# Attention inside a fused attention and gated-expert kernel: the longest probability tile of each step turned by VectorE blocks and transfers instead of by TensorE

## Chip, cores and metric

One core of one Trainium2 chip. The metric is the device time of one launch in microseconds (us). The kernel before takes 591.6 us, the median of three runs (590.75 to 592.96).

## What is computed

x holds 2 sequences of 1024 tokens of width 128. A layernorm, causal attention with 16 heads of width 64 and rotary positions, an output projection, and the sum with x; then a second layernorm and a layer of 8 experts whose tokens are kept only where an expert isn't over its capacity.

```python
qkv = jnp.einsum('btd,ed->bte', x, qkv_w)
q, k, v = to_heads(q), to_heads(k), to_heads(v)
q = q * cos + _rotate_half(q) * sin
k = k * cos + _rotate_half(k) * sin
scores = jnp.einsum('bhqd,bhkd->bhqk', q, k) * scale
scores = jnp.where(causal[None, None], scores, -jnp.inf)
attn = jax.nn.softmax(scores, axis=-1)
out = jnp.einsum('bhqk,bhkd->bhqd', attn, v)
return jnp.einsum('bte,de->btd', out, out_w)
```

## The kernel before

**Steps.** The attention is 16 steps: 8 pairs of heads by 2 sequences. In the order lists and in the functions, b is the step (its parity says which sequence), c the half of the 1024 queries (0 or 1), j the block of 128 queries in that half (0 to 3), h the head of the pair. Query block (c, j) sees 4c + j + 1 blocks of 128 keys, so (1, 3) is the longest tile: 8 key blocks, 1024 columns for each of the two heads.

**One step.** J0 to J3 project queries and keys of both halves (three matmuls of 512 columns each) into the banks of ring_ps; ScalarE copies them to qk (L562); SyncE swaps halves of heads through transfers into qk_swap (L399), 256 KB each, four a step; GpSimd makes the rotary sum in six passes of 1024 columns (L483, L493), three for each half. V0 and V1 project the values (L917). Scj are the scores (L935): one or two matmuls a head, each into s_ps. VectorE takes the masked maximum of each head and moves the scores to probs (L727, L728), ScalarE makes the exponentials and their sums (L581). Tcjx turn a probability tile: TensorE transposes its 128x128 blocks against the identity into one bank of ring_ps (L948), up to four blocks an item, and VectorE (L736) or ScalarE (L588) copies the bank to pt. A tile of (1, 3) has four such items: T130 to T133, 16 transposes and four copies of 512 columns. Pc0, Pc2, ... multiply v by pt into o_ps (L965), two key blocks an item; ScalarE copies o_ps to o_t (L593); Yc multiplies by the output weights (L980); VectorE adds to y (L750).

**Instructions.** Every fp32 matmul except a transpose stands in the profile as two MATMUL instructions: values are 24 matmuls a step and 48 records. The values of half 1 are 16 matmuls with 512 columns for key blocks 0 to 4 and 384, 256 and 128 for blocks 5 to 7, for each of two heads: 6656 columns in all. Those of half 0 are 8 matmuls and 2560 columns.

**Order.** What each engine does in one frame of its loop is written out by hand in PE_ORDER, DVE_ORDER and ACT_ORDER; an item with "+" belongs to the next step, one with "-" to the step before. A frame of 16 is one step; a partial frame stands ahead of them (only items of step 0 with "+"), and one behind (only items with "-"). SyncE has its order in the function pair. All engines run in order, and wait on counting semaphores. The ring of three banks is handed from use to use in PE's order (bank_free). o_ps is one bank for both halves: values of one half wait until ScalarE has copied those of the other (o_ready). The scores of half 1 use all of s_ps, those of half 0 one half of it, so each scores item waits for VectorE's maxima of the items that had its banks (last_on_scores).

Of the kernel before, what the change touches and what calls it, by code (L numbers as in the profile page):

```python
# [35 lines left out]
CHUNKS = {0: [(0, 2), (2, 4)], 1: [(0, 2), (2, 4), (4, 6), (6, 8)]}  # L36


def items(text):
# [94 lines left out]

def attention_moe_kernel(nc, x, qkv_wT, out_wT, gate_wT, w1T, b1T, w2T, b2, cos, sin, ident_in, mask_in, lower_in, out):
# [13 lines left out]
    with ExitStack() as ctx:  # L149
# [231 lines left out]
        def _(sp):  # L381
# [11 lines left out]
            def swap(p, b):  # L393


                for hf in range(2):
                    sp.wait_ge(qkv_ready, at(4, p, b, max(ACT_J_RANK[2 * hf,], ACT_J_RANK[2 * hf + 1,])))
                    for a in range(2):
                        sp.dma_start(qk_swap[a::2, hf, :, :], qk[1 - a::2, hf, :, :]).then_inc(swapped[hf], 16)  # L399

            def pair(p, first, last):
                if not last:

                    sp.wait_ge(w_split, p + 1)
                    sp.dma_start(w_qk[:, :], qkv_wT[:, bass.ds(p * 384 + 384, 256)]).then_inc(load_w, 16)
                swap(p, 1)
                if not first:

                    sp.wait_ge(y_done[1], at(1, p, -1, 1))
                    sp.dma_start(w_out[:, :], out_wT[bass.ds(p * P, P), :]).then_inc(load_o, 16)  # L410
                if not last:
                    swap(p, 2)

                    sp.wait_ge(v_done, at(2, p, 1, 2))
                    sp.dma_start(w_v[:, :], qkv_wT[:, bass.ds(p * 384 + 640, 128)]).then_inc(load_v, 16)
# [224 lines left out]
        def _(dve):  # L640
# [467 lines left out]
```

## Time and profile before

| what | value |
|---|---|
| median of three runs | 591.6 us |
| the profiled execution | 593.47 us, span 591.7 us |
| TensorE (PE) busy | 547.1 us, 92% |
| VectorE (DVE) busy | 415.4 us, 70% |
| ScalarE (ACT) busy | 337.9 us, 57% |
| GpSimd (POOL) busy | 253.2 us, 43% |
| granted clock, mean | 0.963 |

A row of a timeline gives the start and the length in us, the engine, the line and how many instructions it merges. A matmul's end is modelled and the next one starts ahead of it, so the cost of a group is read from its start to the start of the next group. A row of a group gives busy time and mean ns of one, and behind the bar the idle time just ahead of them. The granted clock (PEclk) is 1.00 at 2.4 GHz.

### The profile page before, as it was taken

The page shows a single profiled execution, that of the slowest core. Times are in us where ns is not written, and L with a number is a line of the kernel's source. Part 1 is how long each engine was busy: PE and PEld are TensorE (multiplying, and loading weights), DVE is VectorE, ACT ScalarE, POOL GpSimd, SP SyncE. Part 2 cuts the span into 40 slices and gives each one's busy share as a digit, 9 for nine tenths or more (in the row PEclk, how much of TensorE's full clock was granted, in tenths as well). Part 3 has the DMA queues.
Part 4 walks back from the last instruction along what each step waited for, and adds up shares of the span by engine and source line. Part 5 has one row for each costly group of instructions (what it writes and reads, how often), then busy time and mean ns, then how long its engine had stood idle before and what let it go on. Part 6 is the DMA issues. An engine that isn't in the chain of part 4 may idle for free.

```text
span 591.7 us, 11954 instructions
## 1 busy us (share of the span) xinstructions
PE 547.1 (92%) x3714; PEld 348.8 (59%) x3714; DVE 415.4 (70%) x1399; ACT 337.9 (57%) x768; POOL 253.2 (43%) x149
## 2 busy tenths in 40 slices
PE   2577999999999999999999999999999999989782
PEld 1344657575766666575757666565757676656542
DVE  5845677678677777776786777677767767776557
ACT  1256666566656656665666566566666664656210
POOL 2709090825345270908164452809082633600434
PEclk9768999999999999999999999999999999999885
DMA  5200000101010101001010101010010101000010
GB/s 171 80 35 37 37 37 13 72 7 72 15 71 1 62 13 49 35 4 71 13 71 4 71 0 65 19 40 35 13 71 4 71 5 73 1 4 1 2 46 26
DMA packets 13638, 22.47 MB, mean 38 GB/s; under 512 B 1840, under 2 KB 9264, under 8 KB 13616
## 3 DMA queue, kind: packets, MB, share of 16 engines
q1 hardware_dynamic: 12752, 20.98, 9.7%
q10 hardware_dynamic: 864, 1.22, 0.6%
q8 instruction: 12, 0.20, 0.1%
q14 instruction: 10, 0.08, 0.0%
HBM read 4.36 MB, written 1.05 MB: 9 GB/s over the span
## 4 chain that ended last, share of the span: by engine, by line
PE 87%; DVE 4%; POOL 3%; issue 2%; ACT 2%; DMA 1%; POOLq 0%; DVEq 0%; ACTq 0%
PE s_ps L935 23%; PE ring_ps L948 23%; PE o_ps L965 22%; PE ring_ps L917 6%; PE ring_ps L980 6%; PE ring_ps L908 3%; PE ring_ps L909 2%; PE ring_ps L910 2%; ACT p_head L581 1%; DVE stats L646 1%; DVE y L750 1%; POOL r L460 1%; DMA y<-in_x 1%; DVE pt L736 0%; POOL p_head L477 0%
## 5 line engine op out<-in xcount | busy, mean ns | idle before, releaser
L581 ACT ACTIVATE p_head<-p_head,neg_max 128x384 f32<-128x384 f32 (+7 forms) x256 | 195.5, 768 | 51.1 <-DVE neg_max L728 51.0
L728 DVE CUSTOM_DVE_ANT_0 p_head<-s_ps,mask 128x384 f32<-128x384 f32 (+7 forms) x256 | 187.5, 754 | 32.9 <-issue 32.9
L483 POOL TENSOR_TENSOR qk<-qk,cos_s 128x1024 f32<-128x1024 f32 x30 | 71.4, 2379 | 260.6 <-DMA qk_swap<-qk 260.6
L935 PE MATMUL s_ps<-qk_r 64*128 64x512 f32 (+3 forms) x768 | 158.1, 524 | 7.9 <-DVE neg_max L728 5.9
L948 PE MATMUL ring_ps<-ident,p_head 128*128 128x128 f32 x1152 | 154.0, 278 | 4.9 <-DVE pt L736 2.7
L948 PEld LDWEIGHTS ring_ps<-ident,p_head 128*128 128x128 f32 x1152 | 126.1, 141 | 41.9 <-issue 29.3
L736 DVE COPY pt<-ring_ps 128x512 f32<-128x512 f32 (+2 forms) x208 | 121.1, 614 | 36.4 <-PE ring_ps L948 35.4
L965 PE MATMUL o_ps<-pt,v 128*64 128x512 f32 (+3 forms) x768 | 133.0, 496 | 0.0
L588 ACT ACTIVATE pt<-ring_ps 128x512 f32<-128x512 f32 (+1 forms) x112 | 64.3, 582 | 94.6 <-PE ring_ps L948 94.6
L935 PEld LDWEIGHTS s_ps<-qk_r 64*128 64x128 f32 x768 | 67.2, 191 | 64.9 <-issue 53.5
L965 PEld LDWEIGHTS o_ps<-pt,v 128*64 128x64 f32 x768 | 52.7, 138 | 79.8 <-issue 68.9
L750 DVE SCALAR_TENSOR_TENSOR y<-ring_ps,inv_sum,y 128x128 f32<-128x128 f32 x256 | 72.2, 345 | 13.5 <-PE ring_ps L980 10.3
L493 POOL TENSOR_TENSOR qk_r<-qk,qk_swap 128x1024 f32<-128x1024 f32 x30 | 71.2, 2374 | 2.5
L727 DVE MEMSET scored<- 128x1 f32 x256 | 15.1, 59 | 81.1 <-PE s_ps L935 80.9
L483 POOL TENSOR_TENSOR qk_swap<-qk_swap,sin_s 128x1024 f32<-128x1024 f32 x30 | 70.6, 2355 | 0.0
L562 ACT ACTIVATE qk<-ring_ps 128x512 f32<-128x512 f32 x64 | 38.3, 598 | 20.7 <-PE ring_ps L910 17.4
L581 ACT ACTIVATION_READ_ACCUMULATOR p_head<-p_head,neg_max 128x1 f32 x256 | 49.2, 192 | 0.0
L570 ACT ACTIVATE v<-ring_ps 128x512 f32<-128x512 f32 x32 | 19.1, 597 | 38.8 <-PE ring_ps L917 38.8
L980 PEld LDWEIGHTS ring_ps<-w_out,o_t 64*128 64x128 f32 x512 | 33.6, 192 | 9.8 <-issue 8.5
L980 PE MATMUL ring_ps<-w_out,o_t 64*128 64x128 f32 x512 | 36.5, 282 | 0.8 <-issue 0.8
L917 PE MATMUL ring_ps<-w_v,xnT 128*128 128x128 f32 x256 | 37.0, 287 | 0.0
L908 PE MATMUL ring_ps<-xnT_hi,w_hi 128*128 128x512 f32 x64 | 30.8, 482 | 5.0 <-DVE xnT_lo L719 4.0
(89 smaller groups left out, 281.0 us busy)
## 6 DMA issues: line engine op xcount, KB each, us to landing
qk_swap<-qk SPq DMA_DIRECT2D x64, 256.0 KB, 2.4
y<-in_x SPq DMA_DIRECT2D x4, 256.0 KB, 7.0
w_qk<-in_qkv_wT SPq DMA_DIRECT2D x8, 128.0 KB, 2.1
out_y<-y SPq DMA_DIRECT2D x1, 1024.0 KB, 5.1
cos_s<-in_cos ACTq DMA_DIRECT2D x1, 512.0 KB, 4.5
sin_s<-in_sin ACTq DMA_DIRECT2D x1, 512.0 KB, 5.7
w_v<-in_qkv_wT SPq DMA_DIRECT2D x8, 64.0 KB, 1.8
w_out<-in_out_wT SPq DMA_DIRECT2D x8, 64.0 KB, 1.9
```

The source lines that it names most:

```text
L483: pool.tensor_tensor(dst[:, hf, :, :], dst[:, hf, :, :], rotary(tab, hf), ALU.mult).then_inc(rope_part, 1)
L493: pool.tensor_tensor(qk_r[:, b % 2, hf, :, :], qk[:, hf, :, :], qk_swap[:, hf, :, :], ALU.add).then_inc(rope_ready, 1)
L581: nc.scalar.activation(rows, rows, ACT.Exp, scale=-1.0, bias=neg_max[:, n:n + 1], accum_out=row_sum[:, b % 2, c, h, j:j + 1]).then_inc(pro ...
L588: nc.scalar.activation(out_rows, in_rows, ACT.Copy).then_inc(pt_act[c], 1)
L728: nc.vector.tensor_tensor_reduce(probs[c][h][:, p_off(c, j):p_off(c, j) + w], s_bank(c, j, h)[:, 0:w], mask[:, 8 * P - w:8 * P], -1.0, 3.4 ...
L736: nc.vector.tensor_copy(out_rows, in_rows).then_inc(pt_dve[c], 1)
L750: ins = nc.vector.scalar_tensor_tensor(out=rows, in0=bank(PE_ITEM["Y", c] + (h,))[:, j * P:(j + 1) * P], scalar=inv_sum[:, c, h, j:j + 1], ...
L917: mm = nc.tensor.matmul(bank(PE_ITEM["V", hf])[:, t * P:(t + 1) * P], xnT[:, col:col + P], w_v[:, :], start=True, stop=True)
L935: mm = nc.tensor.matmul(s_bank(c, j, h)[:, 512 * hf:512 * hf + width], qk_r[rows, b % 2, c, 0, j * P:(j + 1) * P], qk_r[rows, b % 2, hf, 1 ...
L948: mm = nc.tensor.transpose(bank(item)[:, n * P:(n + 1) * P], probs[c][h][:, o:o + P], ident[:, :])
L965: mm = nc.tensor.matmul(o_ps[64 * h:64 * h + 64, first_col:512], v[:, b % 2, ki, 64 * h:64 * h + 64], pt[c][:, h, ki, first_col:512], star ...
L980: mm = nc.tensor.matmul(bank(item + (h,))[:, j * P:(j + 1) * P], o_t[rows, c, j * P:(j + 1) * P], w_out[rows, :], start=True, stop=True)
```

## The change

The tile (1, 3) is no longer turned on TensorE. VectorE turns it in 32x32 blocks (flip: one instruction of 1024 columns for each head, SBUF to SBUF, into by_block), SyncE regroups the blocks with sixteen transfers of 64 KB (regroup, four for each X item: 32 partitions, 2 KB of each), and a new item Q13 multiplies them by the values: 16 matmuls of 128 columns into the last quarter of o_ps. T130 to T133 and P16 are gone; P10 to P14 now cover only the first three query blocks: 14 matmuls and 4608 columns. The order lists of PE, DVE and ACT are new throughout, and SyncE has one of its own. In it the regrouping stands behind the two swaps of the next step and the load of w_qk, and ahead of the loads of w_v and w_out.

```diff
+BLOCK_TURNED = (3,)
+WIDE = 4 - len(BLOCK_TURNED)
+CHUNKS = {0: [(0, 2), (2, 4)], 1: [(0, 2), (2, 4), (4, 4 + WIDE)]}
...
 PE_ORDER = items("""
-    S12 T111- T120- J0+ J1+ T031 T112- J3+ S11 T101- T102- J2+ T020 T132- T131- S13 Y0- P10- P12-
-    P14- P16- S10 T021 T110 T010 T130 T000 S02+ S03+ T123 T121 T030 V0 T133 T100 V1 T122 S00+ Y1-
-    S01+ P00 P02
+    T122- T111- T120- J1+ J0+ J2+ T021 T121- S10 T000 T020 T100- J3+ T010 T030 S12 Y0- P10- P12-
+    P14- S00+ S01+ V0+ T101 T123 T031 S03+ S02+ Y1- P00 P02 S13+ V1+ T112 T110 T102 Q13 S11+
 """)
 
 DVE_ORDER = items("""
-    T010 T000 S020+ T123 T121 T030 S021+ T133 S031+ S030+ S001+ S010+ S011+ S000+ Y10- Y11- T111
-    S120+ S121+ T031+ T112 S110+ T102 S111+ T020+ T132 S131+ T131 S130+ Y01 Y00 S101+ S100+
+    S010+ S011+ S000+ T101 S001+ T123 T031 S030+ S020+ S021+ S031+ Y10- Y11- S130+ S131+ T112 T102
+    T110 Q130+ S111+ S110+ Q131+ T021+ T121 T000+ S101+ S100+ T010+ S120+ Y01 S121+ Y00
 """)
 
 ACT_ORDER = items("""
-    S001 S031 S111- S011 S010 T120- J0+ J1+ S120 J3+ S000 T101- J2+ S021 P0- S131 S121 S130 S030
-    S110 T021 T110 P1- T130 S101 S100 V0 T100 V1 S020+ T122
+    T122- T111- T120- J1+ J0+ J2+ S010 S110 T020 T100- J3+ T030 S031 S101 S121 S100 V0+ P1- S120
+    S000+ S021+ S111 S020+ S001+ P0 V1+ S030+ S130+ S131+ S011+
+""")
+
+SP_ORDER = items("""
+    W0+ W1+ A0 X30 X31 X32 X33 A1 A2
 """)
...
-        pt = [sb(f"pt{c}", [P, 2, 4 * c + 4, 512]) for c in range(2)]
+        pt = [sb("pt0", [P, 2, 4, 512]), sb("pt1", [P, 2, 4 + WIDE, WIDE * P])]
+        by_block = {j: sb(f"by_block{j}", [P, 4, 2, 5 + j, 32]) for j in BLOCK_TURNED}
+        regrouped = {j: sb(f"regrouped{j}", [P, 4, 2, 5 + j, 32]) for j in BLOCK_TURNED}
...
+            def swap(p, b, hf):
+
+                sp.wait_ge(qkv_ready, at(4, p, b, max(ACT_J_RANK[2 * hf,], ACT_J_RANK[2 * hf + 1,])))
+                for a in range(2):
+                    sp.dma_start(qk_swap[a::2, hf, :, :], qk[1 - a::2, hf, :, :]).then_inc(swapped[hf], 16)
+
+            def regroup(p, b, j, keys):
+
+                if keys == 0:
+                    await_step(sp, pv_done[1], PV_EACH[1], p, b - 1, PV_RANK[1, "Q", j])
+                    sp.wait_ge(blocks_turned[j], at(2, p, b, 2))
+                for queries in range(4):
+                    sp.dma_start(regrouped[j][32 * keys:32 * keys + 32, queries, :, :, :],
+                                 by_block[j][32 * queries:32 * queries + 32, keys, :, :, :]).then_inc(blocks_moved[j], 16)
...
+            def flip(p, b, j, h):
+                await_step(dve, blocks_moved[j], 256, p, b - 1, 256)
+                dve.wait_ge(probs_ready[1], at(8, p, b, EXP_RANK[1, j, h]))
+                nc.vector.transpose(by_block[j][:, :, h, :, :].rearrange("p i k q -> p k i q"),
+                                    probs[1][h][:, p_off(1, j):p_off(1, j + 1)]).then_inc(blocks_turned[j], 1)
...
+            def open_values(p, b, c, rank):
+                if rank == 1:
+                    await_step(pe, o_ready[1 - c], 1, p, b if c else b - 1, 1)
+                    pe.wait_ge(v_ready, at(2, p, b, max(ACT_V_RANK[hf,] for hf in range(c + 1))))
+
+            def block_values(p, b, j):
+                open_values(p, b, 1, PV_RANK[1, "Q", j])
+                pe.wait_ge(blocks_moved[j], at(256, p, b, 256))
+                for ki in range(5 + j):
+                    for h in HEADS:
+                        mm = nc.tensor.matmul(o_ps[64 * h:64 * h + 64, j * P:(j + 1) * P],
+                                              v[:, b % 2, ki, 64 * h:64 * h + 64],
+                                              regrouped[j][:, :, h, ki, :], start=(ki == 0), stop=(ki == 4 + j),
+                                              skip_group_check=True)
+                mm.then_inc(pv_done[1], 1)
...
+                cols = WIDE * P if c else 512
                 for ki in range(*CHUNKS[c][n]):
                     first_col = max(0, ki - 4 * c) * P
                     for h in HEADS:
-                        mm = nc.tensor.matmul(o_ps[64 * h:64 * h + 64, first_col:512],
+                        mm = nc.tensor.matmul(o_ps[64 * h:64 * h + 64, first_col:cols],
                                               v[:, b % 2, ki, 64 * h:64 * h + 64],
-                                              pt[c][:, h, ki, first_col:512], start=(ki == 0), stop=(ki == 4 * c + 3),
+                                              pt[c][:, h, ki, first_col:cols], start=(ki == 0),
+                                              stop=(ki == CHUNKS[c][-1][1] - 1),
                                               skip_group_check=True)
```

## Rows read from the trace of the kernel before

**Rows 1.** The page: busy time of each engine, and the clock that was granted.

```profile
PE 547.1 (92%) x3714; PEld 348.8 (59%) x3714; DVE 415.4 (70%) x1399; ACT 337.9 (57%) x768; POOL 253.2 (43%) x149
...
PEclk9768999999999999999999999999999999999885
```

**Rows 2.** Busy time by stretch: length, then busy us (records) of each engine, PEclk, DMA.

```profile
core 0: us, PE busy (x) PEld busy (x) DVE busy (x) ACT busy (x) POOL busy (x), PEclk, DMA share, GB/s
...
188.60:221.20 32.60, 32.60 (x231) 20.93 (x231) 23.41 (x80) 20.57 (x47) 14.10 (x6) 1.00 0.09 34
...
560.00:592.00 32.00, 18.09 (x109) 11.45 (x106) 19.91 (x72) 3.51 (x8) 14.34 (x21) 0.66 0.12 34
```

**Rows 3.** Timeline of PE in one step: start, length, line, shapes, records merged.

```profile
306.34 5.81 PE L965 MATMUL o_ps<-pt,v 128*64 128x512 f32 x32
312.07 1.35 PE L935 MATMUL s_ps<-qk_r 64*128 64x512 f32 x8
313.36 2.11 PE L948 MATMUL ring_ps<-ident,p_head 128*128 128x128 f32 x17
315.40 1.77 PE L935 MATMUL s_ps<-qk_r 64*128 64x384 f32 x8
...
323.76 2.37 PE L965 MATMUL o_ps<-pt,v 128*64 128x512 f32 x16
326.06 1.77 PE L935 MATMUL s_ps<-qk_r 64*128 64x512 f32 x8
```

**Rows 4.** The page: the chain that ended last by line, and groups of two lines.

```profile
PE s_ps L935 23%; PE ring_ps L948 23%; PE o_ps L965 22%; PE ring_ps L917 6%; PE ring_ps L980 6%; PE ring_ps L908 3%; PE ring_ps L909 2%; PE ring_ps L910 2%; ACT p_head L581 1%; DVE stats L646 1%; DVE y L750 1%; POOL r L460 1%; DMA y<-in_x 1%; DVE pt L736 0%; POOL p_head L477 0%
...
L948 PE MATMUL ring_ps<-ident,p_head 128*128 128x128 f32 x1152 | 154.0, 278 | 4.9 <-DVE pt L736 2.7
...
L588 ACT ACTIVATE pt<-ring_ps 128x512 f32<-128x512 f32 (+1 forms) x112 | 64.3, 582 | 94.6 <-PE ring_ps L948 94.6
```

**Rows 5.** Groups by line and shape: busy us, mean ns of one, idle before.

```profile
L965 PE MATMUL o_ps<-pt,v 128*64 128x128 f32 x128 | 12.4, 273 | 0.0
...
L736 DVE COPY pt<-ring_ps 128x512 f32<-128x512 f32 x128 | 86.3, 685 | 24.3 <-PE ring_ps L948 23.3
...
L728 DVE CUSTOM_DVE_ANT_0 p_head<-s_ps,mask 128x1024 f32<-128x1024 f32 x32 | 39.0, 1222 | 1.6 <-issue 1.6
...
L779 DVE TENSOR_TENSOR qk_r<-qk,cos_s 128x1024 f32<-128x1024 f32 x2 | 2.4, 1221 | 0.0
```

**Rows 6.** Timeline of DVE and of POOL in the prologue, 25 to 30 us.

```profile
26.56 2.80 DVE L788 TENSOR_TENSOR qk_r<-qk_r,qk_swap 128x1024 f32<-128x1024 f32 x1
...
25.38 2.90 POOL L477 TENSOR_TENSOR p_head<-p_head,rstd 128x1024 f32<-128x1024 f32 x1
```

**Rows 7.** Swaps: the page's DMA issues (KB, us to landing), then their SyncE issue (ns).

```profile
qk_swap<-qk SPq DMA_DIRECT2D x64, 256.0 KB, 2.4
...
L399 SPq DMA_DIRECT2D qk_swap<-qk x6: 465/533/600, 298.3 to 331.4; - x6
```

**Rows 8.** Timeline of SyncE and of POOL around one swap and one rotary sum.

```profile
298.27 5.75 SPq L399 DMA_DIRECT2D qk_swap<-qk  x4
...
301.23 2.38 POOL L483 TENSOR_TENSOR qk<-qk,cos_s 128x1024 f32<-128x1024 f32 x1 [18.29 <-DMA qk_swap<-qk]
...
308.32 2.38 POOL L483 TENSOR_TENSOR qk<-qk,cos_s 128x1024 f32<-128x1024 f32 x1
```

**Rows 9.** Busy time by stretch while two swaps of 256 KB move: last two are DMA share, GB/s.

```profile
304.00:304.50 0.50, 0.50 (x6) 0.20 (x3) 0.20 (x1) 0.00 (x0) 0.50 (x1) 1.00 0.97 385
304.50:305.00 0.50, 0.50 (x6) 0.27 (x4) 0.00 (x0) 0.00 (x0) 0.50 (x1) 1.00 1.01 402
305.00:305.50 0.50, 0.50 (x8) 0.27 (x6) 0.00 (x0) 0.00 (x0) 0.50 (x1) 1.00 0.67 262
```

**Rows 10.** Timeline of PE at both ends of the kernel.

```profile
34.58 3.36 PE L935 MATMUL s_ps<-qk_r 64*128 64x512 f32 x8 [1.16 <-issue]
...
521.84 1.77 PE L935 MATMUL s_ps<-qk_r 64*128 64x512 f32 x8
...
561.03 7.92 PE L965 MATMUL o_ps<-pt,v 128*64 128x512 f32 x32
```

More of the change, by code:

```diff
@@ L82 @@
 MAX_RANK = ranks(DVE_ORDER, "S")
+FLIP_RANK = {}
+for _j in BLOCK_TURNED:
+    _own = sorted((-i[1], n, i[4]) for n, i in enumerate(DVE_ORDER) if i[0] == "Q" and i[3] == _j)
+    FLIP_RANK.update({(_j, h): n + 1 for n, (_, _, h) in enumerate(_own)})
 EXP_RANK = ranks(ACT_ORDER, "S")
@@ L88 @@
 Y_RANK = ranks(DVE_ORDER, "Y")
-T_EACH = [sum(len(parts_of(c, j)) for j in range(4)) for c in range(2)]
+PV_RANK = {}
+for _c in range(2):
+    _own = sorted((-i[1], n, (i[0], *i[3:])) for n, i in enumerate(PE_ORDER) if i[0] in ("P", "Q") and i[2] == _c)
+    PV_RANK.update({(_c, *key): n + 1 for n, (_, _, key) in enumerate(_own)})
+PV_EACH = [sum(key[0] == c for key in PV_RANK) for c in range(2)]
+T_EACH = [sum(key[0] == c for key in T_RANK) for c in range(2)]
 DVE_T_EACH = [sum(key[0] == c for key in DVE_T_RANK) for c in range(2)]
@@ L127, in placed @@
     return out
-PE_EXTRA = {"first": placed("S03+: XT2 XT3", "P02: XD0"), "over": placed("P16-: GT0 GT1", "Y1-: GL0 GT2 GL1")}
-ACT_EXTRA = {"first": placed("V1: XC2 XC3"), "over": placed("P1-: GC0 GC1 GC2")}
-DVE_EXTRA = {"first": placed("S021+: XR1 XL2", "S030+: XL3"), "last": placed("Y11-: GN0", "Y00: GN1")}
+def placed(*texts):
+    out = {}
+    for text in texts:
+        anchor, rest = text.split(":")
+        out[items(anchor)[0]] = [(word[:2], 0, int(word[2:])) for word in rest.split()]
+    return out
+PE_EXTRA = {"first": placed("S01+: XT2 XT3", "V0+: XD0"), "over": placed("P14-: GT0 GT1", "Y1-: GL0 GT2 GL1")}
+ACT_EXTRA = {"first": placed("S100: XC2 XC3"), "over": placed("P1-: GC0 GC1 GC2")}
+DVE_EXTRA = {"first": placed("S000+: XR1", "S001+: XL2 XL3"), "last": placed("Y11-: GN0", "Y00: GN1")}
 def attention_moe_kernel(nc, x, qkv_wT, out_wT, gate_wT, w1T, b1T, w2T, b2, cos, sin, ident_in, mask_in, lower_in, out):
@@ L391, in _ @@
             sp.dma_start(w_out[:, :], out_wT[0:P, :]).then_inc(load_o, 16)
[L393 to L415, printed above, removed]
@@ new lines, in load_weights @@
+            def load_weights(p, b, kind):
+                if b % 2:
+                    return
+                own = p + b // 2 if b // 2 else p
+                nxt = own + 1
+                if kind == 0 and not (isinstance(nxt, int) and nxt == PAIRS):
+                    sp.wait_ge(w_split, p + (b // 2 + 1))
+                    sp.dma_start(w_qk[:, :], qkv_wT[:, bass.ds(p * 384 + (384 * (b // 2) + 384), 256)]).then_inc(load_w, 16)
+                elif kind == 1 and not (isinstance(nxt, int) and nxt == PAIRS):
+                    sp.wait_ge(v_done, at(2, p, b, 4))
+                    sp.dma_start(w_v[:, :], qkv_wT[:, bass.ds(p * 384 + (384 * (b // 2) + 640), 128)]).then_inc(load_v, 16)
+                elif kind == 2 and not (isinstance(own, int) and own == 0):
+                    sp.wait_ge(y_done[1], at(1, p, b, 0))
+                    sp.dma_start(w_out[:, :], out_wT[bass.ds(p * P + b // 2 * P, P), :]).then_inc(load_o, 16)
@@ L424, in _, with step @@
+            def step(p, b, item):
+                b = b + item[1]
+                if item[0] == "W":
+                    swap(p, b, item[2])
+                elif item[0] == "X":
+                    regroup(p, b, *item[2:])
+                elif item[0] == "A":
+                    load_weights(p, b, item[2])
+            run(sp, SP_ORDER, step, {})
             for c in range(2):
@@ L722, in maxes @@
                 w = KEY_BLOCKS[c, j] * P
-                last = max(T_RANK[c, j, x] for x, part in enumerate(parts_of(c, j)) if part[0] <= h < part[1])
-                await_step(dve, pt_ready[c], T_EACH[c], p, b - 1, last)
+                if c == 1 and j in BLOCK_TURNED:
+                    await_step(dve, blocks_turned[j], 2, p, b - 1, FLIP_RANK[j, h])
+                else:
+                    last = max(T_RANK[c, j, x] for x, part in enumerate(parts_of(c, j)) if part[0] <= h < part[1])
+                    await_step(dve, pt_ready[c], T_EACH[c], p, b - 1, last)
                 dve.wait_ge(scores_ready[c], at(4, p, b, S_RANK[c, j]))
@@ L758, in step @@
                     maxes(p, b, *item[2:])
+                elif item[0] == "Q":
+                    flip(p, b, *item[3:])
                 elif item[0] == "T":
```

30 lines of the change are left out of this document (16 added, 14 removed).

## The prediction

> **What bounds the kernel now.** First the page: PE is busy 92% of the span and its clock stands at 9 tenths or more in all but the first slices and the end [rows 1]. Next the table by stretch: in the middle PE is busy 32.60 of 32.60 us, DVE 23.4, ACT 20.6 and POOL 14.1 [rows 2]. The scores (1, 2) open a step; from one such start (326.06) to that six steps on (521.84) are 195.78 us, so a step takes 32.63 us [rows 3, 10], and all of it is TensorE's. The chain that ended last says the same: PE's lines add up to 87%, with 23% for the transposes, 23% for the scores and 22% for the values [rows 4]. "Busy" could hide waits, but the transposes have 4.9 us of idle time ahead of 1152 records [rows 4], nearly all of it outside the steady part. So a step gets shorter by what is taken from TensorE, until another queue is late.
>
> **What is removed from TensorE.** Sixteen transposes a step. One costs 2.04 / 17 = 0.120 us by starts (313.36 to 315.40) [rows 3]; the chain gives 0.23 x 591.7 / 1152 = 0.118, the busy time 154.0 / 1152 = 0.134 [rows 4]. I take 0.118, the share on the path: 1.89 us a step, 30.2 in all 16, and 34.2 by the dearest row. Fp32 values are priced by columns: those of half 1 take 5.73 us for 6656 columns (306.34 to 312.07), 0.861 ns a column. P10 to P14 keep 4608 columns: 3.97 us, 1.76 less.
>
> **What is added to TensorE.** Q13: 16 matmuls of 128 columns. Nothing of that narrow shape runs in such a row before, so it is bounded. From below: the rate of half 1, 0.110 us each. From above: the busy time of the 128-column values, 2 x 12.4 / 128 = 0.194 [rows 5]. Between: half 0 takes 2.30 us for 2560 columns in 8 matmuls (323.76 to 326.06), half 1 5.73 for 6656 in 16 [rows 3]. Two equations give 0.736 ns a column and 0.052 us a matmul, hence 0.146 for one of 128. That reads off narrow ones, so I take it: 2.34, rounded up to 2.4 us for moving data in runs of 32 columns. The values net +0.64 us a step (0.0 to +1.35), +10.2 us in all (0 to +21.6). TensorE: -1.89 + 0.64 = -1.25 us a step, a step of 31.4 us.
>
> **VectorE.** It loses three copies of 512 columns, 86.3 / 128 = 0.674 us each: -2.02. It gains two flips of 1024 columns. No row shows a block transpose. Rows of 1024 columns take 1.22 us, from PSUM and from SBUF [rows 5]; one took 2.80, beside a POOL instruction that read SBUF [rows 6]. Below 1.1 it can't well go: 1.22 is what all plain ones take. I take 1.2 and keep 2.8. VectorE then has 23.4 - 2.0 + 2.4 = 23.8 us (27.0 with 2.8) of 31.4: it isn't the bound by load, only its places matter (below). The Trainium skill (VectorE: DVE Perf Modes, "The three transpose paths") puts a 128x128 turn in bf16 at 311 ns on VectorE and 390 on TensorE; an estimate from it is 8 x 0.311 = 2.5 us a flip. No run here shows which holds, and the walk below takes both. ScalarE loses one copy of 512, 0.6 us [rows 4].
>
> **SyncE and transfers.** Sixteen transfers a step more, 1 MB, as much as the four swaps. A swap transfer costs SyncE 0.53 us of issue and lands 2.4 us later [rows 7]; while two of them move, the engines carry 385 to 402 GB/s [rows 9], so 1 MB is 2.7 us of data. Two in one pair overlap: the first was issued at 298.27 and POOL, which waits for both, began at 301.23 [rows 8], 2.96 us and not 4.8. Price: 16 x 0.53 = 8.5 us of issue, and 2.4 to land.
>
> **The walk through one new frame** (adding PE_ORDER's items at the prices above; scores about 0.9 ns a column, a projection 0.78 us, an engine 0.2 us after its releaser; 0 is the start of T122-).
> - J0 ends at 3.0, its copy on ScalarE at 3.85, plus 2.96 to POOL's start, plus 7.09 for three passes (301.23 to 308.32 [rows 8]): rotary half 0 at 13.9. S00+ stands at 15.2. Slack 1.3.
> - J3's copy ends at 8.45, two issues and w_qk bring SyncE to 9.9. The flips of this step were made in the frame before, so the regroup starts: 9.9 + 8.5 + 2.4 = 20.8. Q13 stands at 27.5. Slack 6.7. Queued behind on SyncE: w_v (waits for V1+ at 26.3, needed a frame later) and w_out, neither urgent; the next swap is wanted at 3.85 of the next frame.
> - S13+ ends at 25.3, VectorE: two maxima of 1.22, T112, T102, T110 to 29.7, flip 0. Then S111, S110 (S11+ ends at 31.4), flip 1, T021, T121, T000, S101, S100, and only then TensorE's S12 at 8.5 of the next frame, for it needs the banks of S10. With a flip of F us this chain reaches 34.8 + 2F against 31.4 + 8.5 = 39.9: the flips are covered up to F = 2.6. At 1.2 what is last is T000's transposes (6.0 plus 0.2, then 2.1 us of VectorE): S12 may start at 8.3 to 8.5. No slack to speak of.
> - Q13 needs half 0 copied out of o_ps: P02 ends at 23.5, ScalarE at about 25.5. Slack 2.
> So every added piece has a cover, and the narrowest is S12's. If a cover is gone, the cost is that distance, each step.
>
> **Ends.** The first frame starts 34.6 us in, the last values of half 1 begin at 561.03 [rows 10], and there the clock is 0.66 and PE half idle [rows 2]. S13 and S11 of step 0 and both V move into the prologue, and leave the tail; the last values are a third shorter, but frame 0 has little to put between J0+ and S00+ and may wait 3 us for the rotary sum. I take 0, with -6 to +4.
>
> **Sum.** Profiled execution 593.5 us; 16 x (-1.89 + 0.64) = -20.0; everything else 0: 573.5. The median of the three runs is 1.9 lower, so 571.6, and with something for S12's missing slack **572 us**.
>
> **The rivals.**
> - *Flips take the place of the transposes* (VectorE the wait). Speaks for it: two flips lie in the chain to S12. Against: VectorE has 8 us free, and POOL isn't working on SBUF where the flips stand. Above F = 2.6 every us costs 2 us a step: at 2.8 it is 0.4 x 16 = 6, so 578. The gain of 1.25 is gone at F = 3.2; beyond that the kernel is **slower than before**, at 3.5 by some 9 us, 601. Chance 0.07 for the mild form, 0.03 for the one on the other side.
> - *The sixteen transfers don't overlap.* The path from J3 to Q13 holds 16 transfers of d us: late from d = 0.95, slower than before from 1.03. One after another at 2.4 would be 38.4 us and Q13 at 50.7: 23 us a step, about 940 us. [rows 8] speaks against it, at two transfers; that these move 32 partitions to 32 others, no row shows. The Trainium skill (DMA: Bandwidth & Descriptors, "Rules for kernel authors") speaks against this change too: join small transfers, since under 64 KB one pays mostly overhead. The overhead here is latency with 6.7 us of room. Chance 0.03.
> - *TensorE waits instead.* Six of eight scores items wait for VectorE's maxima with under 1 us of room by my walk. If two of them come 0.5 us late each step, 16 us go: 588, within or near no change. For it: in the steady part nothing waits now, so no row tells what latencies do. Against: the old order, in which every scores item waits for maxima in the same way, loses nothing in mid-kernel [rows 2]. Chance 0.08.
> - *Narrow matmuls are dear*: 0.194 each, +0.7 us a step, 583. Chance 0.08.
> - *Better than forecast*: Q13 at 0.110 (-10) or a shorter tail (-6): 557 to 565. Chance 0.06.
> - *No change of kind*: that TensorE keeps its load isn't open; the 16 transposes are gone from its list.
>
> **How the numbers follow.** The forecast, 565 to 578, has 0.65. The range 563 to 583 leaves out the slower cases (0.06), most of the waiting case and the ends of the last two. About 0.5% (3 us) is what a measurement of this kernel can tell from no change. Faster by more: forecast, mild flips, narrow matmuls, better, half of the waiting case: 0.90. Within: 0.04. Slower: 0.06.
>
> **What would show it.** A step of 31.4 us between like items in mid-kernel, PE still busy all of it, with 56 transposes and 76 value records (48 before); Q13 at 2.4 us from start to start; flips of 1.2 us; the sixteenth transfer landed some 7 us ahead of Q13. The prediction is wrong if PE shows idle time ahead of S12 or S00 (VectorE, rotary sum), or ahead of Q13 (transfers), or if Q13 takes over 3 us.

## The result and the profile after

The changed kernel takes 559.3 us, the median of four runs (557.9 to 561.1), against 591.3 us before: ratio 0.946, 95% interval 0.942 to 0.949. That is 32 us less where 20 were forecast, and 4 us below the range. The direction came as predicted, and so did the mechanism, less work on the engine that is the bound; the size didn't.

The page of the changed kernel, to be held against [rows 1, 4]:

```profile
PE 513.7 (92%) x3906; PEld 349.2 (63%) x3906; DVE 421.2 (76%) x1383; ACT 330.4 (59%) x752; POOL 252.3 (45%) x149
...
PE s_ps L992 25%; PE ring_ps L1005 18%; PE o_ps L1037 17%; PE ring_ps L974 6%; PE o_ps L1019 5%; PE ring_ps L1053 5%; PE ring_ps L965 3%; PE ring_ps L967 2%; PE ring_ps L966 2%; DVE stats L690 1%; DVE y L803 1%; POOL r L504 1%; DMA y<-in_x 1%; ACT p_head L625 1%; POOL p_head L521 0%
...
L1005 PE MATMUL ring_ps<-ident,p_head 128*128 128x128 f32 x896 | 120.3, 278 | 2.4 <-DVE pt L783 1.9
...
L788 DVE STREAM_TRANSPOSE by_block<-p_head 128x1024 f32<-128x1024 f32 x32 | 39.6, 1238 | 1.1 <-ACT p_head L625 1.1
...
regrouped<-by_block SPq DMA_DIRECT2D x256, 64.0 KB, 2.0
```

TensorE's busy time falls by 33.4 us, from 547.1 to 513.7, and the span by 35.1 (556.6 against 591.7 in the profiled executions). A flip is 1.24 us, a regrouping transfer lands after 2.0 us. Part of the 35.1 us is the clock and not the kernel: the two profiled executions differ in the prologue, where PE's granted clock (the figure third from the end) was at the lower level, 0.50, for most of 10 us before and not after. In other launches of either kernel time and mean clock go together: the kernel before took 589.9 to 590.6 us with 0.976 and 593.2 to 594.2 with 0.960 to 0.965, the changed kernel 557.9 and 558.5 with 0.976 and 0.980, 560.0 and 561.1 with 0.968 and 0.964. So the whole is better taken from the medians, 32.1 us. Before, then after:

```profile
30.00:40.00 10.00, 6.75 (x20) 3.51 (x19) 5.77 (x25) 4.35 (x14) 0.00 (x0) 0.52 0.00 0
...
30.00:40.00 10.00, 6.47 (x31) 3.57 (x29) 6.14 (x22) 4.86 (x15) 0.00 (x0) 1.00 0.00 0
```

The table by stretch (columns as in [rows 2]) says that TensorE is still the only bound in mid-kernel:

```profile
300.00:400.00 100.00, 100.00 (x789) 67.95 (x787) 77.73 (x266) 65.22 (x149) 52.02 (x26) 1.00 0.27 75
```

One step of PE's timeline, for [rows 3]; the groups are again priced from start to start:

```profile
303.13 1.51 PE L1005 MATMUL ring_ps<-ident,p_head 128*128 128x128 f32 x11
304.57 1.77 PE L992 MATMUL s_ps<-qk_r 64*128 64x512 f32 x8
...
312.38 1.29 PE L1005 MATMUL ring_ps<-ident,p_head 128*128 128x128 f32 x10
313.60 1.97 PE L1019 MATMUL o_ps<-regrouped,v 128*64 128x128 f32 x32
315.50 1.56 PE L992 MATMUL s_ps<-qk_r 64*128 64x512 f32 x8
316.99 1.53 PE L1005 MATMUL ring_ps<-ident,p_head 128*128 128x128 f32 x12
318.41 0.49 PE L965 MATMUL ring_ps<-xnT_hi,w_hi 128*128 128x512 f32 x1
...
327.94 4.09 PE L1037 MATMUL o_ps<-pt,v 128*64 128x384 f32 x28
331.96 0.38 PE L992 MATMUL s_ps<-qk_r 64*128 64x128 f32 x2
```

Q13 runs from 313.60 to 315.50: 1.90 us, 0.119 for each of its 16 narrow matmuls. P10 to P14 take 327.94 to 331.96, 4.02 us. Together the values of half 1 cost 5.92 us against 5.73 before: +0.19 a step, not +0.64. Where Q13 ends nothing waits. SyncE's timeline of the same step:

```profile
290.04 5.58 SPq L430 DMA_DIRECT2D qk_swap<-qk  x4
295.92 0.35 SPq L449 DMA_DIRECT2D w_qk<-in_qkv_wT  x1
296.47 10.09 SPq L438 DMA_DIRECT2D regrouped<-by_block  x16
312.73 0.34 SPq L452 DMA_DIRECT2D w_v<-in_qkv_wT  x1
...
320.72 5.58 SPq L430 DMA_DIRECT2D qk_swap<-qk  x4
```

From swap to swap a step is 30.68 us. Before, the steps in mid-kernel take 32.57 and 32.63 us in turn, 32.60 on average. The sixteen transfers are issued in 10.1 us, the last lands near 308.5, and Q13 starts at 313.6: about 5 us of room.

The two ends of the kernel, to be held against [rows 10]:

```profile
48.23 1.77 PE L992 MATMUL s_ps<-qk_r 64*128 64x512 f32 x8
54.06 1.65 PE L992 MATMUL s_ps<-qk_r 64*128 64x128 f32 x8 [4.06 <-POOL qk_r L537]
...
508.26 1.77 PE L992 MATMUL s_ps<-qk_r 64*128 64x512 f32 x8
```

The scores (1, 2) of the first frame start 13.6 us later than before (48.23 against 34.58), and after those of the last frame (508.26) only 48.3 us are left, against 69.9. The 15 steps between take 460.0 us against 487.3. These rows, too, hold the slower prologue of the execution before.

### The profile page after: what moved, and what is told of

It reads as the page before. It is cut to its first block, busy times and chain, and to the rows that moved or that the text cites. A ratio compares the mean times of both kernels' runs of the same rounds, so it can differ in the third digit from the quotient of the medians.

```text
span 556.6 us, 12501 instructions
## 1 busy us (share of the span) xinstructions
PE 513.7 (92%) x3906; PEld 349.2 (63%) x3906; DVE 421.2 (76%) x1383; ACT 330.4 (59%) x752; POOL 252.3 (45%) x149
## 3 DMA queue, kind: packets, MB, share of 16 engines
q10 hardware_dynamic: 864, 1.22, 0.6%
## 4 chain that ended last, share of the span: by engine, by line
PE 85%; POOL 5%; DVE 5%; ACT 2%; issue 2%; DMA 1%; SPq 0%; POOLq 0%; DVEq 0%; ACTq 0%
PE s_ps L992 25%; PE ring_ps L1005 18%; PE o_ps L1037 17%; PE ring_ps L974 6%; PE o_ps L1019 5%; PE ring_ps L1053 5%; PE ring_ps L965 3%; PE ring_ps L967 2%; PE ring_ps L966 2%; DVE stats L690 1%; DVE y L803 1%; POOL r L504 1%; DMA y<-in_x 1%; ACT p_head L625 1%; POOL p_head L521 0%
## 5 line engine op out<-in xcount | busy, mean ns | idle before, releaser
L625 ACT ACTIVATE p_head<-p_head,neg_max 128x128 f32<-128x128 f32 (+7 forms) x256 | 195.1, 766 | 78.8 <-DVE neg_max L775 78.8
L775 DVE CUSTOM_DVE_ANT_0 p_head<-s_ps,mask 128x256 f32<-128x256 f32 (+7 forms) x256 | 184.7, 754 | 41.0 <-issue 40.9
L992 PE MATMUL s_ps<-qk_r 64*128 64x512 f32 (+3 forms) x768 | 151.7, 514 | 8.3 <-POOL qk_r L537 4.1
L1005 PE MATMUL ring_ps<-ident,p_head 128*128 128x128 f32 x896 | 120.3, 278 | 2.4 <-DVE pt L783 1.9
L1005 PEld LDWEIGHTS ring_ps<-ident,p_head 128*128 128x128 f32 x896 | 100.6, 142 | 18.8 <-issue 5.1
L783 DVE COPY pt<-ring_ps 128x512 f32<-128x512 f32 (+2 forms) x160 | 89.5, 593 | 26.0 <-PE ring_ps L1005 25.8
L1037 PE MATMUL o_ps<-pt,v 128*64 128x384 f32 (+3 forms) x704 | 103.5, 442 | 0.0
L632 ACT ACTIVATE pt<-ring_ps 128x512 f32<-128x512 f32 (+1 forms) x96 | 51.7, 580 | 37.3 <-PE ring_ps L1005 37.2
L974 PEld LDWEIGHTS ring_ps<-w_v,xnT 128*128 128x128 f32 x256 | 32.6, 200 | 17.4 <-issue 17.4
L788 DVE STREAM_TRANSPOSE by_block<-p_head 128x1024 f32<-128x1024 f32 x32 | 39.6, 1238 | 1.1 <-ACT p_head L625 1.1
```

The source lines that it names most:

```text
L625: nc.scalar.activation(rows, rows, ACT.Exp, scale=-1.0, bias=neg_max[:, n:n + 1], accum_out=row_sum[:, b % 2, c, h, j:j + 1]).then_inc(pro ...
L632: nc.scalar.activation(out_rows, in_rows, ACT.Copy).then_inc(pt_act[c], 1)
L775: nc.vector.tensor_tensor_reduce(probs[c][h][:, p_off(c, j):p_off(c, j) + w], s_bank(c, j, h)[:, 0:w], mask[:, 8 * P - w:8 * P], -1.0, 3.4 ...
L974: mm = nc.tensor.matmul(bank(PE_ITEM["V", hf])[:, t * P:(t + 1) * P], xnT[:, col:col + P], w_v[:, :], start=True, stop=True)
L992: mm = nc.tensor.matmul(s_bank(c, j, h)[:, 512 * hf:512 * hf + width], qk_r[rows, b % 2, c, 0, j * P:(j + 1) * P], qk_r[rows, b % 2, hf, 1 ...
L1005: mm = nc.tensor.transpose(bank(item)[:, n * P:(n + 1) * P], probs[c][h][:, o:o + P], ident[:, :])
```

## Experiments

Each ran beside the kernel before, on the same chip; the times below are medians, the ratios have their 95% interval.

**The tile turned on TensorE again, in the new order.**

```diff
-BLOCK_TURNED = (3,)
+BLOCK_TURNED = ()
-CHUNKS = {0: [(0, 2), (2, 4)], 1: [(0, 2), (2, 4), (4, 4 + WIDE)]}
+CHUNKS = {0: [(0, 2), (2, 4)], 1: [(0, 2), (2, 4), (4, 6), (6, 8)]}
 PE_ORDER
-    P14- S00+ S01+ V0+ T101 T123 T031 S03+ S02+ Y1- P00 P02 S13+ V1+ T112 T110 T102 Q13 S11+
+    P14- P16- S00+ S01+ V0+ T101 T123 T031 T130 T131 S03+ S02+ T132 T133 Y1- P00 P02 S13+ V1+ T112 T110 T102 S11+
```

VectorE copies T130, T132 and T133, ScalarE T131; the flips and the X items are gone.

> The new order, but tile (1, 3) turned on TensorE again: T130 and T131 behind T031, T132 and T133 behind S02+, P16 back, no flips, no sixteen transfers. Theory one, that the step is the sum of TensorE's prices wherever the items stand, and the new order itself brings nothing: this is the kernel before in another order, a step of 32.6 us and 591 us. Theory two, that the block turn saves 16 x 0.12 - 0.19 = 1.73 us a step and the new order the rest of the 1.95 as well as 8 us at the ends: a step of 30.68 + 1.73 = 32.4 us and about 580 to 583 us (559.3 + 27.7 = 587 if the ends are shorter because of the block turn and not because of the order).

626.9 us, ratio 1.057 (1.052 to 1.062): slower than either kernel, and neither expectation had it. The step is 35.09 us, and TensorE waits in it:

```profile
307.00 1.09 PE L1005 MATMUL ring_ps<-ident,p_head 128*128 128x128 f32 x8
309.45 1.16 PE L1053 MATMUL ring_ps<-w_out,o_t 64*128 64x128 f32 x16 [1.35 <-DVE pt L783]
...
317.47 1.56 PE L992 MATMUL s_ps<-qk_r 64*128 64x512 f32 x8 [0.42 <-DVE neg_max L775]
```

Y1 needs the bank of T132, which VectorE copies behind four maxima. The idle time is 1.9 us a step, and with some 0.2 us of tail and latency for each of three waits about 32.5 us of work is left, near the sum of prices (32.4); that is an estimate, and it can't tell 32.4 from the 32.6 of the kernel before. What came on top is waits. The four big turns don't fit into the new order where I put them; other places weren't tried.

**The block turn in the old order.**

```diff
 PE_ORDER
-    S12 T111- T120- J0+ J1+ T031 T112- J3+ S11 T101- T102- J2+ T020 T132- T131- S13 Y0- P10- P12-
-    P14- P16- S10 T021 T110 T010 T130 T000 S02+ S03+ T123 T121 T030 V0 T133 T100 V1 T122 S00+ Y1-
+    S12 T111- T120- J0+ J1+ T031 T112- J3+ S11 T101- T102- J2+ T020 S13 Y0- Q13- P10- P12-
+    P14- S10 T021 T110 T010 T000 S02+ S03+ T123 T121 T030 V0 T100 V1 T122 S00+ Y1-
 DVE_ORDER
-    S120+ S121+ T031+ T112 S110+ T102 S111+ T020+ T132 S131+ T131 S130+ Y01 Y00 S101+ S100+
+    S120+ S121+ T031+ T112 S110+ T102 S111+ T020+ S131+ S130+ Y01 Y00 Q131+ Q130+ S101+ S100+
```

> The block turn in the old order: T130 to T133 and P16 taken out of the old lists, Q13 put ahead of P10 of the next frame, the flips behind Y00, SyncE as in the changed kernel but with the load of w_v one frame later. Theory two, that the order has a share of its own: a step of 32.63 - 1.73 = 30.9 us, the ends as before, 591.3 - 27.7 = 563 to 565 us. Theory one, that the block turn alone makes the whole difference: a step of 30.7 us and 559 us. Over 575 us would say that the block turn needs the new order because something waits (flips or transfers too late for Q13).

575.6 us, ratio 0.972 (0.967 to 0.977), a step of 31.65 us in mid-kernel (31.60 and 31.70 in turn). That is over the 575 at which the expectation looks for a wait. Half of the gain is there without the new order. The rest is lost in two waits:

```profile
305.31 1.64 PE L1006 MATMUL ring_ps<-ident,p_head 128*128 128x128 f32 x13
307.28 1.77 PE L993 MATMUL s_ps<-qk_r 64*128 64x384 f32 x8 [0.33 <-DVE neg_max L776]
...
326.06 0.54 PE L1006 MATMUL ring_ps<-ident,p_head 128*128 128x128 f32 x3
327.14 1.99 PE L993 MATMUL s_ps<-qk_r 64*128 64x512 f32 x8 [0.54 <-DVE neg_max L776]
...
329.95 1.97 PE L1020 MATMUL o_ps<-regrouped,v 128*64 128x128 f32 x32
331.75 4.04 PE L1038 MATMUL o_ps<-pt,v 128*64 128x384 f32 x28
335.72 1.35 PE L993 MATMUL s_ps<-qk_r 64*128 64x512 f32 x8
```

At 327.14 it is S13 that waits for the maxima of S11. Before, 11 transposes stood between them; T132 and T131 are gone and 3 are left. The transposes weren't only a cost, they covered VectorE. The other wait is S02 behind S10's maxima, where T130 is gone and 13 transposes are left of 17.

The last three lines show something else. Here Q13 stands right ahead of P10, and it costs 1.80 us; alone, in the changed kernel, it costs 1.90.

**The same, with Y0 put into the hole.**

```diff
-    S12 T111- T120- J0+ J1+ T031 T112- J3+ S11 T101- T102- J2+ T020 S13 Y0- Q13- P10- P12-
+    S12 T111- T120- J0+ J1+ T031 T112- J3+ S11 T101- T102- J2+ T020 Y0- S13 Q13- P10- P12-
```

> The block turn in the old order, with Y0 moved ahead of S13 (on VectorE Y01 and Y00 ahead of S131+) and so 1 us of work put where T132 and T131 used to cover the maxima of S11; the flips now end ahead of S10. In the run without this TensorE waited 0.33 and 0.54 us a step, and more by the latency of each. Theory, that the old order misses only that cover: a step of 30.4 to 30.7 us, 556 to 562 us, as fast as the new order. If the step stays at 31.5 us, the wait only moves to another maximum, and a dense order has to be searched anew.

587.4 us, ratio 0.992 (0.990 to 0.995): worse than without the move, a step of 32.5 us and within 1% of the kernel before. The wait went to another engine, since Y0 now comes before ScalarE has copied half 0 out of o_ps:

```profile
303.95 1.16 PE L1054 MATMUL ring_ps<-w_out,o_t 64*128 64x128 f32 x16 [1.38 <-ACT o_t L638]
```

S02's wait (0.34 us) stays too. In this run and in the one before, the flips have ended 0.6 to 0.8 us ahead of S10's maxima, so the flips didn't open it. That leaves the missing T130, which no run puts back alone. The one hand move that was tried didn't mend the old order.

**Narrow matmuls.** The loop of P10 to P14 gets pieces of 128 columns:

```diff
+                    pieces = [(n, n + P) for n in range(first_col, cols, P)] if c else [(first_col, cols)]
+                    for lo, hi in pieces:
+                        for h in HEADS:
+                            mm = nc.tensor.matmul(o_ps[64 * h:64 * h + 64, lo:hi],
```

> The changed kernel with P10 to P14 cut into pieces of 128 columns: 36 matmuls a step instead of 14, the same 4608 columns. The fit that the prediction used (0.736 ns a column and 0.052 us a matmul) expects 22 x 0.052 = 1.14 us a step, 18 us in all, 577.5 us. If a narrow matmul costs what Q13's did (1.90 / 16 = 0.119 us), P10 to P14 take 36 x 0.119 = 4.28 us against 4.02: 0.26 us a step, 4 us in all, 563.5 us.

560.4 us, ratio 0.945 (0.940 to 0.949), level with the changed kernel and below both numbers. PE's timeline:

```profile
329.39 4.15 PE L1039 MATMUL o_ps<-pt,v 128*64 128x128 f32 x72
333.48 0.93 PE L992 MATMUL s_ps<-qk_r 64*128 64x128 f32 x8
```

36 narrow matmuls take 4.09 us, 14 wide ones took 4.02: 0.003 us for each added one, and not 0.052.

**Flips made twice and three times**, the extra ones into a tile that nobody reads:

```diff
+                for again in range(2):
+                    nc.vector.transpose(unread[:, again, h, :, :, :].rearrange("p i k q -> p k i q"),
+                                        probs[1][h][:, p_off(1, j):p_off(1, j + 1)])
                 nc.vector.transpose(by_block[j][:, :, h, :, :].rearrange("p i k q -> p k i q"),
```

> The changed kernel with each flip made twice (once more into a tile that nobody reads): 2.48 us of VectorE where 1.24 stand. The prediction's walk says that flips are covered up to 2.6 us: 559 to 562 us. By the rows of the changed kernel the first doubled flip just fits in the 1.41 us of idle behind it, and the second makes T000's copy 0.3 us late: at most 0.3 us a step, 564 us. The rival, that every us of VectorE counts since it is 78% busy: 2 x 1.24 x 16 = 40 us, 599 us. With three flips in place of one 604 us were measured, so the edge lies between.

560.6 us, ratio 0.945 (0.942 to 0.948), and a step of 30.75 us: 2.48 us of flip are as good as covered.

> The changed kernel with each flip made three times (two more times into a tile that nobody reads), so 3.7 us of VectorE where 1.24 stand. The prediction's walk covers flips up to 2.6 us and charges 2 us a step for each us beyond: 2 x (3.7 - 2.6) = 2.2 us a step, 35 us in all, 594 us, no faster than the kernel before. By the changed kernel's own rows (1.4 us idle behind the first flip, T021's bank wanted about 1.7 us after its copy) it is 2.5 us a step, 597 us. The rival theory, that VectorE is far from being the bound (78% busy, 84 to 90% with four more flips) and absorbs them: under 570 us.

604.2 us, ratio 1.020 (1.015 to 1.025), slower than before. With 3.6 to 3.7 us TensorE waits ahead of T020 for the bank of T021, whose copy is queued behind the second flip:

```profile
313.88 0.44 PE L1009 MATMUL ring_ps<-ident,p_head 128*128 128x128 f32 x2
316.00 1.12 PE L1009 MATMUL ring_ps<-ident,p_head 128*128 128x128 f32 x7 [1.68 <-DVE pt L784]
```

The edge at 2.6 us of the prediction's walk lies between the two runs, but the wait stands ahead of T020 and not ahead of S12, where the walk had it. The cost beyond the edge is not one number. Between the Q13 of one frame and the next are 32.65 us in five frames and 34.2 to 34.3 in the others, with the same idle time of 1.68 us. The table by stretch, with one frame of the one kind and one of the other (134 and 240), has the difference in the clock:

```profile
134.00:168.00 34.00, 32.32 (x242) 21.96 (x240) 28.09 (x82) 20.14 (x46) 14.06 (x6) 0.95 0.23 67
240.00:274.00 34.00, 32.33 (x270) 22.14 (x265) 29.41 (x87) 21.47 (x49) 15.37 (x8) 1.00 0.24 69
```

Behind the same wait the clock fell to 0.50 in nine frames and not in five. In the first kind the records behind the wait are slow, a projection's third matmul taking 0.63 us where it takes 0.39. So one and the same wait costs 2.0 us a step, or 3.6 with the slow stretch behind it. When it is the one and when the other stays open.

**Transfers made twice**, again with the copies into an unread tile; the waits of the flips and of Q13 are for all 32:

```diff
                     sp.dma_start(regrouped[j][32 * keys:32 * keys + 32, queries, :, :, :],
                                  by_block[j][32 * queries:32 * queries + 32, keys, :, :, :]).then_inc(blocks_moved[j], 16)
+                    sp.dma_start(unread[32 * keys:32 * keys + 32, queries, :, :, :],
+                                 by_block[j][32 * queries:32 * queries + 32, keys, :, :, :]).then_inc(blocks_moved[j], 16)
```

> The changed kernel with each regrouping transfer followed by a copy of itself into a tile that nobody reads: 32 transfers of 64 KB a step. The changed kernel issues 16 in 10.1 us and has about 5.7 us between the last landing and Q13. By that 32 take 20.2 us, Q13 is 4.4 us late each step, 70 us in all, 629 us, and up to 650 us if TensorE's clock falls to 0.5 behind such a wait as it did in the kernel with two tiles turned. If the sixteen are issued and moved beside other work with far more room than that, as their share of the engines' time suggests (1 MB is 2.7 us of data), the time stays at 559 to 565 us.

669.1 us, ratio 1.129 (1.124 to 1.134), over both numbers. The wait ahead of Q13 is as expected, but what follows it is slower too. PE's timeline, and the table by stretch (columns as in [rows 2]):

```profile
335.00 3.68 PE L1022 MATMUL o_ps<-regrouped,v 128*64 128x128 f32 x32 [3.77 <-DMA unread<-by_block]
338.61 1.22 PE L995 MATMUL s_ps<-qk_r 64*128 64x512 f32 x2
```

```profile
330.00:335.00 5.00, 1.23 (x12) 0.95 (x10) 3.12 (x8) 4.05 (x9) 0.00 (x0) 0.90 0.41 94
335.00:340.00 5.00, 5.00 (x36) 4.12 (x38) 1.25 (x1) 0.00 (x0) 0.00 (x0) 0.50 0.00 0
```

The granted clock falls to 0.50, the lower level (1.2 GHz), right behind 3.8 us without matmuls, and Q13 takes 3.61 us where it took 1.90. In mid-kernel the steps are 37.0 and 38.0 us in turn, with waits of 4.4 and 3.8 us. Of the excess of 6.8 us the wait is 4.1 on average, the slower Q13 1.7 and the scores behind it, 2.55 us instead of 1.49, 1.1. The 32 transfers are issued one each 0.63 us, as the 16 were: the time from one issue to the next on SyncE sets their length.

**Two tiles turned by blocks.**

```diff
-BLOCK_TURNED = (3,)
+BLOCK_TURNED = (2, 3)
 PE_ORDER
-    T122- T111- T120- J1+ J0+ J2+ T021 T121- S10 T000 T020 T100- J3+ T010 T030 S12 Y0- P10- P12-
-    P14- S00+ S01+ V0+ T101 T123 T031 S03+ S02+ Y1- P00 P02 S13+ V1+ T112 T110 T102 Q13 S11+
+    T111- J1+ J0+ J2+ T021 S10 T000 T020 T100- J3+ T010 T030 S12 Y0- P10- P12-
+    P14- Q12- S00+ S01+ V0+ T101 T031 S03+ S02+ Y1- P00 P02 S13+ V1+ T112 T110 T102 Q13 S11+
 SP_ORDER
-    W0+ W1+ A0 X30 X31 X32 X33 A1 A2
+    W0+ W1+ A0 X30 X31 X32 X33 X20 X21 X22 X23 A1 A2
```

> The block turn for the second longest tile as well: (1, 2), two flips of 896 columns behind S020+ and S031+, sixteen more transfers behind the first sixteen, Q12 as the last item of half 1's values. Prices of the changed kernel: 14 transposes less, -1.69 us, 14 narrow matmuls, +1.67, 1792 columns less at 0.861 ns, -1.54: a step of 29.1 us, 534 us. The rival is SyncE: 36 transfers a step at 0.6 us are 22 us, and behind them waits the swap that the rotary sum needs. If that is late, TensorE waits ahead of S00 and the time stays above 545 us; above 559 the second tile isn't worth it.

576.5 us, ratio 0.973 (0.968 to 0.978), and the reason is neither of the two. With 22 uses in a ring of three banks, the rule for the last use gives T102 the bank of T112, two uses back, and VectorE copies that late:

```profile
322.08 0.44 PE L1005 MATMUL ring_ps<-ident,p_head 128*128 128x128 f32 x2 [2.24 <-DVE pt L783]
322.45 3.11 PE L1019 MATMUL o_ps<-regrouped,v 128*64 128x128 f32 x32
325.49 2.04 PE L992 MATMUL s_ps<-qk_r 64*128 64x512 f32 x8
```

```profile
324.00:326.00 2.00, 2.00 (x18) 1.66 (x16) 0.80 (x1) 0.00 (x0) 0.00 (x0) 0.50 0.38 86
```

In this frame the clock falls to 0.50 behind the wait, and Q13 takes 3.04 us. That is the exception. The wait of 2.1 to 2.2 us stands in fourteen steps, and the clock falls in three of them; those take 32.8 to 32.9 us and the others 31.1 to 31.4. One frame earlier:

```profile
290.79 0.44 PE L1005 MATMUL ring_ps<-ident,p_head 128*128 128x128 f32 x2 [2.07 <-DVE pt L783]
291.15 1.97 PE L1019 MATMUL o_ps<-regrouped,v 128*64 128x128 f32 x32
```

So what this run lost, it lost mostly to the wait; the clock is three times 1.6 us, 5 us in all.

**Two tiles, with the ring and one flip mended.**

```diff
-if len(USES) % RING == 1:
-    BANK[USES[-1]] = 1
+for _n, _use in enumerate(USES):
+    BANK[_use] = _n % 3 if _n < 5 else (0, 2, 1)[(_n - 5) % 3]
 DVE_ORDER
-    S010+ S011+ S000+ T101 S001+ T031 S030+ S020+ Q121 S021+ S031+ Q120 Y10- Y11- S130+ S131+ T112 T102
+    Q121 S010+ S011+ S000+ T101 S001+ T031 S030+ S020+ S021+ S031+ Q120 Y10- Y11- S130+ S131+ T112 T102
```

> Both longest tiles turned by blocks as in the run before, with two things mended: T102 no longer has the bank that T112 had two uses earlier (the two short reuses of the ring are now at T000 and at T111, where the copy is long done), and the flip of (1, 2, 1) stands ahead of S010+. If the 2.2 us that TensorE waited ahead of T102, and the clock of 0.5 behind that wait, were all that was wrong, the step is 29.1 to 29.4 us and the time 534 to 540 us. If SyncE's 32 transfers (23 us a step) push the swap, TensorE waits for the rotary sum ahead of S00 and the time is 545 to 560 us.

537.3 us, ratio 0.906 (0.901 to 0.910): faster than both kernels. The page of this run, then PE's and SyncE's timelines:

```profile
PE 487.6 (91%) x4066; PEld 346.2 (64%) x4066; DVE 437.6 (81%) x1383; ACT 314.8 (59%) x720; POOL 253.2 (47%) x149
```

```profile
322.64 1.70 PE L1019 MATMUL o_ps<-regrouped,v 128*64 128x128 f32 x28
324.55 0.93 PE L992 MATMUL s_ps<-qk_r 64*128 64x128 f32 x8 [0.21 <-POOL qk_r L537]
```

```profile
290.58 22.24 SPq L438 DMA_DIRECT2D regrouped<-by_block  x32
313.07 0.37 SPq L452 DMA_DIRECT2D w_v<-in_qkv_wT  x1
313.72 0.33 SPq L455 DMA_DIRECT2D w_out<-in_out_wT  x1
314.16 4.42 SPq L430 DMA_DIRECT2D qk_swap<-qk  x4
```

A step is 28.9 us in mid-kernel. SyncE has no gap left between w_out and the next swap, and S00 waits 0.21 us for the rotary sum in the frame shown, and in three of the first frames 0.3 to 2.6 us. The wait ahead of T102 is gone; the ring and the flip were changed together, so the share of each isn't known. By the spacing of 0.63 us, an estimate, a third tile on this queue would not fit: its transfers are another 10 us or so.

## Why the prediction was right and wrong

**The bound: right.** TensorE fills the step before and after, and a step shortens by what leaves it.

**Transposes: nearly right.** 16 x 0.118 = 1.89 us a step were forecast. All transposes of a step took 8.51 us before (72, from start to start over the whole step) and take 6.75 now (56 in six groups, three of them shown above): 1.76 less.

**The narrow matmuls: the first step that failed.** "Two equations give 0.736 ns a column and 0.052 us a matmul, hence 0.146", rounded up to 2.4 us. It is 1.90 us, 0.119 each. The values net +0.19 and not +0.64, which is 7.2 us over 16 steps. The two equations read the difference in rate between half 0 (0.898 ns a column) and half 1 (0.861) as a cost of each matmul; cutting P10 to P14 into 36 pieces added 0.003 us a piece. The rounding up for runs of 32 columns had no row behind it. The lower bound, 0.110 at half 1's own rate, was the near one, and the text named it.

The same two rows can be read with the fixed cost on the group, a run of like matmuls, and not on the matmul. Then they give 0.837 ns a column and 0.156 us a group: 1.87 us for Q13 (1.90 measured) and 4.01 for P10 to P14 (4.02). It also fits that Q13 costs 0.10 us less where it stands beside P10. This is an estimate from two rows that later ones bear out; no run was made to test it.

**"Everything else 0": the second step that failed.** The prediction priced no change of the new order on TensorE, and gave no reason. The scores of a step take 8.76 us after against 9.00 before and the projections 2.98 against 3.15. That is 0.41 us a step, 6.6 us in all. Priced in the same way, the new order with the tile turned on TensorE has 8.88 and 2.97, the old order with the block turn 9.00 and 3.16. So most of it goes with the order and not with the block turn. Both have fewer changes between kinds of item in the new order: S00 and S01 stand together, and J1, J0, J2. That the grouping does it is read from the timelines and fits the cost of a group above; it isn't tested alone. The terms add up: -1.76 + 0.19 - 0.41 = -1.98 against -1.95 for the step priced here (-1.92 on average), 31 us over 16 steps.

**How the number left the range.** Neither step did it alone. With Q13 at its measured price the same sum gives 572 - 7.2 = 564.8 us, inside 563 to 583. The scores and projections take another 6.6 off, the transposes give 2.1 back, and about 1 is left for the ends: 559.3.

**The ends: taken as 0, with -6 to +4.** By the profiled executions 31 of the 35.1 us in span are the steps, and 4 are left; but most of that is the clock of the prologue. By the medians 32.1 - 31 leaves about 1, well inside the bound. The rotary wait in frame 0 came as said (4.06 us for some 3).

**VectorE: right in size, not in place.** Flips of 1.24 us against 1.2; the walk's cover of 2.6 us stood between 2.48 (no cost) and 3.7 (slower than before). But it was worked out for the chain to S12, and what waited at three flips was T020, for the copy of T021. That the edge of one chain fits the other is in part luck. The price beyond the edge was 2.2 us a step at three flips; it is 2.0 where the clock holds and 3.6 where it falls, hence 604 us for an expected 594. The estimate of 2.5 us a flip was worked out from the Trainium skill (VectorE: DVE Perf Modes, "The three transpose paths"), which has 311 ns for one 128x128 turn in bf16. Eight such turns in one fp32 instruction took half of the estimate, and the measurement decides.

**Transfers: right on the whole.** They stand 0.63 us apart and not 0.53, so the sixteen take 10.1 us and leave some 5 of room for 6.7. They overlap, and the rival of one after another at 2.4 us fell. That the room is small is shown by the doubled run. The rule of joining small transfers (the Trainium skill, DMA: Bandwidth & Descriptors, "Rules for kernel authors") has its point here on SyncE's queue. The issue of a 64 KB transfer took 0.59 us (0.63 to the next one), that of a 256 KB one 0.53: it doesn't shrink with the bytes, and two tiles fill the queue.

**"TensorE waits instead": it didn't happen, and the order is why.** In the old order the same block turn loses about 1 us a step to two waits, just the 16 us that the rival put on it. In the new one it loses none. So the block turn alone, put into the old order, is worth 16 to 18 us, and the order that goes with it as much again. For an order made by hand the chance of 0.08 would have been far too small: of the five lists made by hand here four had a new wait in every step, and the fifth was mended from one of them.

**The range.** The case "better than forecast" had 0.06 and was to hold 557 to 565. 559.3 lies in it, in part by luck: Q13 near its lower bound accounts for 7 of the 13 us by which the forecast missed, and the rest comes mostly from scores and projections, which no case had. The bounds of Q13 were in the text, and the range left the lower one out.

## What to carry to other kernels

Where one engine is full all through a loop, price an added narrow operation from both bounds and let the range hold both. A fixed cost fitted from two groups is not a row; ask too whether it belongs to each operation or to each change of kind, for then a new order has a price of its own. An operation taken off the full engine also takes away the time in which another engine kept up, so look at which wait stood just behind it: the same change was worth 3% in one order and 5% in the other. When moves from engine to engine pay once, try the next tile, but first look for the queue that issues them; here the second tile brought another 22 us and filled it.

## What was not expected of the hardware

- The same TensorE wait was followed by a granted clock of 0.50 in some steps and not in others. With three flips it followed a wait of 1.6 to 1.7 us in nine of fourteen steps, with two tiles a longer wait of 2.1 to 2.2 us in three of fourteen. With doubled transfers it followed every wait but the first, which was 3.5 us (the others were 3.8 to 6.1). The 32 records of Q13 then took 3.04 and 3.61 us instead of 1.90. Behind the waits of 0.33 and 0.54 us in the old order the clock stayed at 1.00. What decides it, these runs don't show; the length of the wait alone doesn't.
- Narrow fp32 matmuls of 128 columns, 64 output rows, cost by their columns: 36 of them 4.09 us, 14 wide ones with the same columns 4.02.
- A block turn of 1024 fp32 columns with 32-column runs scattered in its output took 1.24 us, as long as the masked maximum of that width (1.22).
